# Eight-stage transformer megakernel: query low parts one unit later in the second attention; in the first, score waits by halves and another order of its last period

### Which function is being tuned?

```
# layer 0: 32 heads of 128, queries from x, keys and values from the context
score = einsum('bqhd,bkhd->bhqk', h_q, h_k) + position_bias[None]
score = softmax(where(m, score, -inf))
attn = einsum('bhqk,bkhd->bqhd', where(m, score, 0.0), h_v).reshape(b, lq, H * DH)
x = x + (hidden_states + attn @ w_out.T)
...
# layer 1: 8 key heads of 16, 4 query heads to each
q = (queries @ Wq).reshape(b, s, KV_HEADS, GROUP, HEAD_DIM)
attn = softmax(einsum('bqhgd,bkhd->bhgqk', q, k) * scale)
x = x + einsum('bhgqk,bkhd->bqhgd', attn, v).reshape(b, s, EMBED) @ Wo
...
# layer 2: top k of the channel map (rank rounds run early, in layer 0)
_, topk_idx = lax.top_k(moveaxis(channel_map, 1, 2), k)
```

### Which lines change?

In layer 0, `scores` waits for the first half of its queries or keys and then for the second, where it waited for both. In the last period, VectorE's final ranking round and the end of that ranking move from ahead of the last head's bias to behind its normalisation; the copy of the transposed probabilities of head 30 moves ahead of the last head's row maximum; and the high parts of head 30's result move from VectorE to ScalarE, ahead of the last head's exponentials. In layer 1, `query_low(1, g)` runs in unit g + 1 where it ran in unit g; `query_high(1, 0)` stays in unit 0 and the others move to unit g + 1, and all of them now stand ahead of `copy_probs`.

```diff
-                def scores(h, j, needed):
-                    pe.wait_ge(ring_drained, needed)
+                def scores(h, j, first_half, both):
                     wait(pe, scores_read, 2 * h)
                     for half in range(2):
+                        pe.wait_ge(ring_drained, both if half else first_half)
...
-                    scores(h, 0, 8 if first else at(p - 1, "k_even1") + 1)
+                    if first:
+                        scores(h, 0, 7, 8)
+                    else:
+                        scores(h, 0, at(p - 1, "k_even1") + 1, at(p - 1, "k_even1") + 1)
...
-                    scores(h + 1, 1, at(p, "k_odd") + 2)
+                    scores(h + 1, 1, at(p, "k_odd") + 1, at(p, "k_odd") + 2)
...
                     copy_probs(h)
+                    if last:
+                        heads_high(h, 0)
                     exps(h + 1, 1)
...
-                def add_bias(h, j):
+                def add_bias(h, j, ahead_of_top=None):
...
+                    if ahead_of_top:
+                        ahead_of_top()
                     dve.wait_ge(scores_read, 2 * h + 2)
                     wait(dve, exp_done, B * h)
                     dve.tensor_reduce(top[:, :], probs[j][:, :, :], AX.X, ALU.max, negate=True).then_inc(top_ready, 1)
...
-                            rank_round(p - 1, 3 + m)
-                        rank_end(p - 1)
+                            if m < 3 or not last:
+                                rank_round(p - 1, 3 + m)
+                        if not last:
+                            rank_end(p - 1)
...
-                    add_bias(LAST, 1)
-                    copy_probs(LAST - 1)
-                    for half in range(2):
-                        dve.wait_ge(h_full, 2 * (LAST - 1) + half + 1)
-                        dve.tensor_copy(heads[0][:, 0, half * HALF:(half + 1) * HALF], bank[6 + half][:, :]
-                                        ).then_inc(h_hi, 1)
+                    add_bias(LAST, 1, lambda: copy_probs(LAST - 1))
                     heads_low(LAST - 1, 0)
                     normalise(LAST, 1)
+                    rank_round(N - 2, ROUNDS)
+                    rank_end(N - 2)
                     copy_probs(LAST)
                     heads_low(LAST, 1)
...
                     act.activation(probs[u % 2][:, :, :], probs[u % 2][:, :, :], ACT.Exp).then_inc(exp_done, 1)
...
+                    if u == 0:
+                        query_high(1, 0)
+                    if 2 <= u <= G:
+                        query_high(1, u - 1)
                     if u >= 1:
                         copy_probs(u - 1)
-                    if u < G:
-                        query_high(1, u)
...
-                    if u < G:
-                        query_low(1, u)
+                    if 1 <= u <= G:
+                        query_low(1, u - 1)
```

### What does the profiler show before the change?

One profiled execution on the slowest core, in us unless ns is written; L12 is line 12 of the kernel. 1 busy time (PEld: TensorE's weight loads), 2 busy tenths in 40 slices (PEclk: granted clock), 3 DMA queues, 4 the chain that ended last, 5 costly groups with the idle time before them and its releaser, 6 DMA issues. The chain is left out here.

```text
span 1856.2 us, 29556 instructions
## 1 busy us (share of the span) xinstructions
PE 1786.5 (96%) x10312; PEld 1504.4 (81%) x10312; DVE 1414.3 (76%) x2854; ACT 650.3 (35%) x1783; POOL 672.8 (36%) x453
## 2 busy tenths in 40 slices
PE   8999999999999999997998998879999999999998
PEld 6888889889988889986875665675888888888886
DVE  7767777777777777776546867879788888888886
ACT  5432232123333223224025765530343433343333
POOL 6643343444443333332150003434443333243331
PEclk9999999999999999999999998989999999999999
DMA  4111101111111110111010002010111110111011
GB/s 173 62 51 51 51 23 49 36 45 51 51 51 51 51 48 24 34 40 59 2 46 20 1 26 69 24 64 1 46 35 35 34 35 33 34 34 36 32 35 46
DMA packets 32026, 78.27 MB, mean 42 GB/s; under 512 B 4096, under 2 KB 10944, under 8 KB 31584
## 3 DMA queue, kind: packets, MB, share of 16 engines
q1 hardware_dynamic: 31968, 77.50, 12.8%
HBM read 75.39 MB, written 2.10 MB: 42 GB/s over the span
## 5 line engine op out<-in xcount | busy, mean ns | idle before, releaser
L658 POOL TENSOR_TENSOR l0x_comb<-l0x_neg,l0x_bias 128x1024 f32<-128x1024 bf16 x32 | 69.0, 2155 | 371.8 <-DVE l0x_probs L1056 358.5
L950 ACT ACTIVATE l0x_probs_t<-bank 128x512 f32<-128x512 f32 x32 | 19.1, 597 | 500.6 <-PE bank L795 500.6
L2910 POOL TENSOR_TENSOR l3x_q<-l3x_q,l3x_cross 128x512 f32<-128x512 f32 x64 | 89.8, 1407 | 187.9 <-DVE l3x_q L1881 187.9
L39 PE MATMUL bank<-l0x_w_v_hi,ctx_lo 128*128 128x256 f32 x512 | 144.9, 283 | 0.0
L37 PE MATMUL bank<-l0x_w_v_hi,ctx_hi 128*128 128x256 f32 x512 | 144.9, 283 | 0.0
L38 PE MATMUL bank<-l0x_w_v_lo,ctx_hi 128*128 128x256 f32 x512 | 144.9, 283 | 0.0
L934 ACT ACTIVATE l0x_probs<-l0x_probs,l0x_top 128x129 f32<-128x129 f32 x256 | 99.4, 390 | 53.3 <-DVE l0x_top L1060 53.3
L3097 ACT ACTIVATE l3x_probs<-l3x_probs,l3x_top 128x128 f32<-128x128 f32 x256 | 99.1, 389 | 38.1 <-DVE l3x_top L3178 38.0
L37 PE MATMUL bank<-ctx_hi,l0x_w_k_hi 128*128 128x512 f32 x256 | 104.0, 406 | 7.7 <-DVE ctx_lo L1138 7.7
L1100 DVE TENSOR_TENSOR x<-x,bank 128x512 f32<-128x512 f32 x120 | 82.1, 684 | 37.4 <-PE bank L39 37.4
L37 PE MATMUL bank<-l3x_qin_hi,l3x_w_q_hi 128*128 128x512 f32 x256 | 105.2, 411 | 2.2 <-ACT l3x_v L3131 1.9
(11 more groups left out here) (488 smaller groups left out, 5330.4 us busy)
## 6 DMA issues: line engine op xcount, KB each, us to landing
l0x_raw_k<-L_k_dram SPq DMA_DIRECT2D x32, 256.0 KB, 3.4
l0x_raw_v<-L_v_dram SPq DMA_DIRECT2D x16, 512.0 KB, 3.3
l0x_raw_q<-L_q_dram SPq DMA_DIRECT2D x16, 512.0 KB, 4.3
l0x_raw_o<-L_o_dram SPq DMA_DIRECT2D x16, 512.0 KB, 3.4
l3x_raw<-L_q_dram SPq DMA_DIRECT2D x16, 512.0 KB, 3.3
l3x_raw<-L_o_dram SPq DMA_DIRECT2D x16, 512.0 KB, 3.3
kv_raw<-L_kv_dram SPq DMA_DIRECT2D x8, 512.0 KB, 3.4
l0x_ctx_raw<-ctx_t_dram SPq DMA_DIRECT2D x4, 512.0 KB, 5.3
```

The source lines that it names most:

```text
L39: return pe.matmul(out, lhs[1], rhs[0], start=False, stop=stop)
L658: pool.tensor_tensor(comb[:, :, :], neg[:, :, :], bias[:, j:j + 1, :].to_broadcast([P, B, P]), ALU.add).then_inc(comb_ready, 1)
L950: act.activation(probs_t[:, 0:BH, :], bank[6][:, :].rearrange("p (b n) -> p b n", b=BH), ACT.Copy).then_inc(t_act, 1)
L2910: pool.tensor_tensor(dst[:, part], dst[:, part], cross[n][:, :], ALU.add).then_inc(rotated, 1)
```

### What were the times without the change?

| what | value |
|---|---|
| median of 3 runs | 1857.78 us (1857.41 to 1859.46) |
| the profiled execution's own time | 1858.16 us |
| its span in the profile | 1856.2 us |
| PE busy in the span | 1786.5 us (96%) |
| DVE busy in the span | 1414.3 us (76%) |
| ACT busy in the span | 650.3 us (35%) |
| PE busy from 36 to 62 us (layer 0, first period) | 24.43 of 26.00 us |
| PE busy from 62 to 815 us (layer 0, loop) | 753.00 of 753.00 us |
| PE busy from 815 to 872 us (layer 0, last period and what follows) | 48.49 of 57.00 us, granted clock 0.94 |
| PE busy from 970 to 1002 us (layer 1, first units) | 25.41 of 32.00 us, granted clock 0.92 |
| PE busy from 1002 to 1120 us (layer 1, the other units) | 113.78 of 118.00 us |

### Did it help?

The edit saved 0.63% of the run time.

The changed kernel takes 1846.04 us (median of 6 runs, 1844.37 to 1851.29) where the kernel before took 1858.88 us beside it: a ratio of 0.9937, 95% interval 0.9922 to 0.9951, so 11.7 us faster (9.1 to 14.5). One of the six executions of the kernel before took 3096.02 us; the ratio leaves it out, so the gain is taken from the ratio and not from the two medians, which lie 12.8 us apart.

The account below looks back on a forecast made before the run. TensorE was taken to pace the kernel, full in layer 0's loop, so only three unrolled stretches could pay: 1.4 + 3.4 + 3.0 = 7.8 us, giving 1850 us, 8 times in 10 between 1846.5 and 1854 us.

Parts of the forecast that it names:

- the three places: Layer 0's first and last periods and layer 1's first units, unrolled, where TensorE waits for VectorE or ScalarE: 7.8 us together.
- the two terms below: The forecast gains of layer 0's last period, 3.4 us, and of layer 1's first units, 3.0 us.
- The first period: Layer 0's start: first halves of the score blocks hide waits of 0.79 and 0.78 us; about 1.4 us gained.
- The last period: Layer 0's end: head 30's output products start near 838.6 instead of 841.90, the last copy comes sooner; 3.4 us gained.
- the moved ranking was to hold VectorE until 846: Layer 0's last period: normalisation ends near 842.7, ranking then holds VectorE to about 846, where the copy from 849.44 goes.
- little depends on whether TensorE's clock still falls there: Layer 0's last period: the 3.4 us gain was said to depend little on a fall of TensorE's clock.
- Layer 1: First units: low parts wait less than 2.52 us, unit 5 shift goes from 997.16 to about 994.2; 3.0 us gained.
- a little more: Stretches with the clock at 0.94 and 0.92: some further gain, given no size, if the clock stays up.
- No later give-back: Code behind the three places: everything hangs on TensorE's order, so none of the gain was expected to be lost later.

### Why was the prediction right, and two of its terms too small?

- The main cause of the 11.7 us: TensorE waits less for VectorE and ScalarE in three unrolled places, and behind two of these waits its clock no longer falls. By the two traces the places give 1.4, 5.9 and 6.4 us, 13.7 us together, of which about 9.4 us are waits and 4.3 us clock; 1.5 us of it went in unchanged code ahead of the first place and between the second and the third, so that 12.1 us reach layer 1's feed-forward block. With useless products put into TensorE's gaps of the kernel before, and no wait shortened, the kernel was 4.3 us faster (ratio 0.9977, 0.9967 to 0.9987): that is the clock's part, measured by itself.
- The forecast was 7.8 us, 1850 us with a range of 1846.5 to 1854 us. The direction, the three places and the path to the end were right; the measured 1846.04 us lie 0.5 us below the lower end of the range, because the two terms below were too small.
- The places were right. TensorE was taken to be full in the loop of the first attention, so that only the unrolled ends could pay, and that an earlier start would pass through. The loop ran at 753.00 of 753.00 us before and after, and the 1.39 us won at its head are still there at its end.
- The first period was forecast at 1.4 us and gave 1.39 us: the first halves of the scores hide the drains of the second halves (0.79 and 0.78 us of idle time).
- The last period was forecast at 3.4 us and gave 5.87 us. The waits were sized well: the output products of head 30 begin 3.6 us earlier behind the weighing, the forecast said 3.3. Two steps failed. First, the moved ranking was to hold VectorE until 846 and so delay the last head's copy; its end was taken at the 1.75 us that it had before. Moved, it took 0.29 us, the median of its 16 executions before (0.294 us): beside the 1.75 us, GpSimd was running a subtraction (833.09 to 835.44), and the end of the ranking finished right behind it, at 835.59; none of the other 15 had GpSimd at work beside it. The copy began at 842.93, 1.07 us behind the start of its transposes, where it had been 1.08 us before: the ranking no longer held it back. Had the end still taken 1.75 us, the copy would have come about 1.5 us later (an estimate from 842.66 + 1.75 us). Second, "little depends on whether TensorE's clock still falls there", which followed from the first, since a copy held until 846 leaves nothing for faster products to win: 2.25 us did depend on it. The granted clock of 836 to 852 us was 0.79 before and is 1.00 now, and the 18 products took 4.21 us instead of 6.46 us.
- With the edits of the last period alone the kernel was 5.2 us faster (0.9972, 0.9962 to 0.9981); with its ranking moved alone, 3.9 us (0.9979, 0.9969 to 0.9988), and the clock still fell, to 0.89 in that window.
- Layer 1 was forecast at 3.0 us and gave 6.40 us. The mechanism was right: the low part of the first group waits for nothing, the others 1.61 us (forecast 1.7) instead of 2.52 us, and the scores of unit 6 follow those of unit 2 by 3.33 us less. Two terms behind them were left out: 2.06 us of products at the low clock, which had fallen behind a gap of 2.6 us, and 1.0 us of the weighing's wait for copied probabilities, which the same edits remove. The prediction named the clock, as "a little more" that could come; in the two places together it was 4.3 us. With the edits of layer 1 alone TensorE's stretch from unit 2 to unit 7 was 21.13 us, as in the changed kernel (21.14), against 27.54 us before, and the kernel 4.8 us faster (0.9974, 0.9962 to 0.9985).
- The parts add up: 4.8 + 5.2 us by timing and 1.4 us by trace are 11.4 us, measured 11.7 us for the whole. The intervals of the two timings are about 4 us wide each, so this is no sharp test; the 1.4 us were not run by themselves.
- The Trainium skill, TensorE: Matmul & The Clock Gate, What's actually happening, says that the engine's clock follows how busy it has recently been. The traces agree: at both places the products behind the gaps ran at half the rate before (0.427 us from one to the next, 0.23 us now), and filling the gaps alone kept the rate up.
- "No later give-back" was too sure, but no run shows that the change gives anything back. In the profiled execution 0.75 us went between the last period of layer 0 and the units of layer 1, and 5.5 us in layer 1's feed-forward block, all unchanged code; at the boundary in front of layer 1 the clock was at 0.83 and at the block's start at 0.74, both 1.00 before. With the edits of layer 1 alone, which come only behind that boundary, the clock there was 0.83 too, so an earlier start is not needed for it. The block took 54.18 us here (1113.13 to 1167.31), 50.69 us with the edits of layer 1 alone, and 48.39 to 48.78 us in the four other traces, among them one of a kernel that reached it 6.2 us earlier than the kernel before. Timings of the changed kernel range over 6.9 us, those of the kernel before over about 4 us. What lets the clock fall in such a place in one execution and not in another stays open.
- The Trainium skill, GPSIMD Engine Reference, Specifications, says that GpSimd shares its SBUF interfaces with VectorE and that some VectorE instructions contend with it. The 1.75 against 0.29 us agree, and so do two other VectorE instructions beside the same subtraction that kept their 0.28 us; that the slowed instruction is of a kind the page names, no run here shows.

### What carries over to other kernels?

A gap in front of TensorE can cost half-rate products behind it besides its own length (here 2.25 and 2.06 us): read the granted clock of the stretch behind each gap (0.79 and 0.83 here) before sizing what closing the gap is worth. It does not always: behind a gap of 2.33 us in code that the change does not touch (1161.53 us before, 1153.28 us now) the products ran at the full rate in the kernel before (0.39 us) and at half of it in the changed one (0.63 us). When an instruction is moved, take its price from all its executions and see what ran beside it, not from the one at the old place (1.75 us there, 0.29 us in the median). Work that does not feed the next engine, such as the ranking here, belongs behind the last operation that does: moving the ranking alone took 3.9 us off.

### What did the runs show of the hardware that was not expected?

- Products without any use made the kernel faster: 36 of them in idle gaps took 4.3 us off 1859 us.
- One VectorE instruction of 256 elements per partition, the end of the ranking, took 0.276 to 0.295 us in every place but one; there, beside a GpSimd subtraction of 2.35 us, it took 1.75 us in each of the traces that kept it in that place (the kernel before, the one with filled gaps, the one with layer 1's edits alone).
- In the two edited places the clock followed each place's own edit: with the edits of one place alone it stayed at 1.00 there and fell to 0.79 or 0.83 in the other. In unchanged code it was not so orderly: the same feed-forward block took 48.39 to 48.78 us in four of the six traces and 50.69 and 54.18 us in the two others.
